# Causal mask of a transformer block added by trimmed 32-row products instead of a GpSimd selection

## What was changed

The mask product is cut up. The old one multiplies the 128-row identity with a 128 x 256 mask. The new one has four steps of four products; step i adds the mask of 32 rows of the diagonal block, from 32-row operands, to the columns where that strip has masked entries only: 256, 192, 128 and 64 columns for the two diagonal blocks together. Each product uses one row group and adds to one head's bank. It is used for all scores by query and, as `SELECTED` is empty, for all scores by key; GpSimd's `causal` and its 12 calls are gone. TensorE gets more fillers (products of 128 x 512 whose result is not used): 6 among the first modulation products, and 11 instead of 3 later on, beside the 16 at the start that stay. All engines' lists are ordered anew, and some steps change engine: magnitudes of weight chunks 1 and 2, the shift copies of batches 0 and 1, one copy of weighed heads in each batch and the first `modulated1` go from VectorE to ScalarE, among others; `values_out` of batch 0, `modulated1` of batch 1, `modulated2` of batch 0 and the shift copy of batch 2 are among those that go the other way; some squares go from ScalarE to GpSimd.

```diff
-SELECTED = (1, 2, 3)
+SELECTED = ()
...
-        maskq = consts[:, P:3 * P]
-        maskk = consts[:, 3 * P:5 * P]
-        select = consts[:, 5 * P:5 * P + NQUAD * P].rearrange("p (u n) -> p u n", u=NQUAD)
+        unit = consts[:, P:3 * P - ROWS]
+        above = consts[:, 3 * P - ROWS:4 * P - ROWS]
+        below = consts[:, 4 * P - ROWS:5 * P - ROWS]
+        select = consts[:, 5 * P - ROWS:].rearrange("p (u n) -> p u n", u=NQUAD)
...
# GpSimd's list: for batches 1, 2, 3 and the four steps u
-            pool.wait_ge(exps_done, 10)
-            causal(1, 0).then_inc(causal_done, 1)
...
+            def one_row(rows, i):
+
+                return unit[rows, P - ROWS * (i + 1):2 * P - ROWS * (i + 1)]
+
+            def diagonals(blocks):
+
+                return blocks.rearrange("p (a n) -> p a n", n=P)
...
# modulation(n, at)
+                        if n == 0 and (j, t) != (1, CT - 1):
+                            keep_warm(2, NBANKS - 1)
...
# scores_by_query(b, u, at, at2)
-                for g in range(4):
-                    last = mm(to[g][:, P:HW], ident16, maskq, start=False, stop=True)
+                for i in range(4):
+                    n = P - ROWS * i
+                    for g in range(4):
+                        rows = slice(ROWS * g, ROWS * (g + 1))
+                        last = mm(diagonals(to[g][:, P:HW])[:, :, P - n:P], one_row(rows, i), above[rows, 0:n].unsqueeze(1)
+                                  .to_broadcast([ROWS, 2, n]), start=False, stop=(i == 3))
...
# scores_by_key(b, u, at, at2)
                 if b not in SELECTED:
-                    for g in range(4):
-                        last = mm(to[g][:, 0:T], ident16, maskk, start=False, stop=True)
+                    for i in range(3, -1, -1):
+                        n = ROWS * (i + 1)
+                        for g in range(4):
+                            rows = slice(ROWS * g, ROWS * (g + 1))
+                            last = mm(diagonals(to[g][:, 0:T])[:, :, 0:n], one_row(rows, i), below[rows, P - n:P].unsqueeze(1)
+                                      .to_broadcast([ROWS, 2, n]), start=False, stop=(i == 0))
...
# VectorE's list
-            magnitudes(1).then_inc(magnitudes_done, 1)
...
# ScalarE's list
+            magnitudes(1).then_inc(magnitudes_act, 1)
...
# TensorE's list
+            keep_warm(2, 2)
             scores_by_query(1, 1, 2, 4).then_inc(scores_by_query_done, 1)
...
             scores_by_query(1, 2, 2, 4).then_inc(scores_by_query_done, 1)
+            pe.wait_ge(exps_done, 2)
+            keep_warm(6, 0)
             scores_by_query(1, 3, 0, 6).then_inc(scores_by_query_done, 1)
...
+            turn_heads(0, 1, 3).then_inc(turn_heads_done, 1)
+            pe.wait_ge(divided_done, 1)
             keep_warm(3, 2)
...
# constants on the host
-    masked = np.where(np.arange(P)[None, :] > np.arange(P)[:, None], np.float32(MASKED), np.float32(0.0))
+    row, col = np.arange(P)[:, None] % ROWS, np.arange(2 * P - ROWS)[None, :]
+    unit = (col == P - ROWS + row).astype(np.float32)
+    above = np.where(col[:, :P] > row, np.float32(MASKED), np.float32(0.0))
+    below = np.where(col[:, :P] < P - ROWS + row, np.float32(MASKED), np.float32(0.0))
...
-    consts = np.concatenate([ident, masked, masked, masked.T, masked.T, select.reshape(P, -1)], 1).astype(bf16)
+    consts = np.concatenate([ident, unit, above, below, select.reshape(P, -1)], 1).astype(bf16)
```

More of the change, by code:

```diff
@@ L596, in _ @@
-            weight_signs(0).then_inc(weight_signs_done, 1)
+            act.wait_ge(group_scale_done, 1)
+            spread_scales(0).then_inc(spread_scales_done, 1)
+            act.wait_ge(gate_rows_done, 1)
+            gate_rows_out(6).then_inc(gate_rows_out_done, 1)
             act.wait_ge(wraw_in[1], 16)
             weights_bf16(1).then_inc(weights_bf16_done, 1)
+            act.wait_ge(project_v_done, 2)
+            values_out(1, 7).then_inc(values_out_act, 1)
+            act.wait_ge(weights_bf16_done, 2)
@@ L612, in _ @@
-            values_out(1, 7).then_inc(values_out_act, 1)
-            act.wait_ge(inverse_deviation1_done, 4)
-            normalized1(3).then_inc(normalized1_done, 1)
-            spread_scales(0).then_inc(spread_scales_done, 1)
+            magnitudes(2).then_inc(magnitudes_act, 1)
+            act.wait_ge(scores_by_key_done, 1)
+            exps(0, 0, 0, 0).then_inc(exps_done, 1)
+            exps(0, 0, 1, 6).then_inc(exps_done, 1)
             act.wait_ge(group_scale_done, 2)
             spread_scales(1).then_inc(spread_scales_done, 1)
-            act.wait_ge(scores_by_key_done, 1)
@@ L989, in _ @@
+            maxima(0, 0, 0, 4).then_inc(maxima_done, 1)
+            maxima(0, 0, 1, 6).then_inc(maxima_done, 1)
+            dve.wait_ge(weights_bf16_done, 1)
+            magnitudes(0).then_inc(magnitudes_dve, 1)
+            dve.wait_ge(magnitudes_dve, 1)
+            group_scale(0).then_inc(group_scale_done, 1)
             dve.wait_ge(scores_by_query_done, 2)
             maxima(0, 1, 0, 0).then_inc(maxima_done, 1)
-            maxima(0, 1, 1, 6).then_inc(maxima_done, 1)
-            dve.wait_ge(weights_bf16_done, 1)
@@ L1103, in _ @@
             signed(2).then_inc(signed_done, 1)
+            dve.wait_ge(h2_high_done, 1)
+            h2_low(0).then_inc(h2_low_done, 1)
             dve.wait_ge(signed_done, 3)
             less_weights(nc.vector, 2).then_inc(less_weights_done, 1)
+            dve.wait_ge(project_out_done, 2)
+            dve.wait_ge(biased_x_done, 2)
+            residual(1, 4).then_inc(residual_done, 1)
+            dve.wait_ge(scores_by_query_done, 9)
+            maxima(2, 0, 0, 0).then_inc(maxima_done, 1)
+            maxima(2, 0, 1, 2).then_inc(maxima_done, 1)
+            dve.wait_ge(residual_done, 2)
+            moments2(1).then_inc(moments2_done, 1)
+            dve.wait_ge(scores_by_query_done, 10)
+            maxima(2, 1, 0, 0).then_inc(maxima_done, 1)
+            maxima(2, 1, 1, 4).then_inc(maxima_done, 1)
             dve.wait_ge(less_weights_done, 3)
@@ new lines, in _ @@
+            heads_out(3, 0, 0).then_inc(heads_out_dve, 1)
+            dve.wait_ge(scores_by_query_done, 11)
+            maxima(2, 2, 0, 2).then_inc(maxima_done, 1)
+            maxima(2, 2, 1, 4).then_inc(maxima_done, 1)
+            dve.wait_ge(hidden_high_done, 2)
+            hidden_low(nc.vector, 0, 1).then_inc(hidden_low_dve, 1)
+            dve.wait_ge(silus_done, 4)
+            hidden(0, 3, 6).then_inc(hidden_done, 1)
+            dve.wait_ge(h2_high_done, 2)
+            h2_low(1).then_inc(h2_low_done, 1)
@@ new lines, in _ @@
+            dve.wait_ge(scores_by_query_done, 12)
+            maxima(2, 3, 0, 0).then_inc(maxima_done, 1)
+            maxima(2, 3, 1, 2).then_inc(maxima_done, 1)
+            dve.wait_ge(maxima_done, 24)
+            split_maxima(2).then_inc(split_maxima_done, 1)
+            dve.wait_ge(silus_done, 5)
+            dve.wait_ge(hidden_low_dve, 1)
+            dve.wait_ge(squares_pool, 1)
+            hidden(1, 0, 6).then_inc(hidden_done, 1)
+            dve.wait_ge(scores_by_query_done, 13)
+            maxima(3, 0, 0, 2).then_inc(maxima_done, 1)
@@ new lines, in _ @@
+            maxima(3, 0, 1, 4).then_inc(maxima_done, 1)
+            dve.wait_ge(hidden_high_done, 3)
+            hidden_low(nc.vector, 0, 2).then_inc(hidden_low_dve, 1)
+            dve.wait_ge(silus_done, 6)
+            dve.wait_ge(hidden_low_dve, 2)
+            dve.wait_ge(squares_act, 1)
+            hidden(1, 1, 0).then_inc(hidden_done, 1)
+            dve.wait_ge(scores_by_query_done, 14)
+            maxima(3, 1, 0, 2).then_inc(maxima_done, 1)
+            dve.wait_ge(square_sums_done, 1)
@@ new lines, in _ @@
+            mean_squares(0, 5).then_inc(mean_squares_done, 1)
+            maxima(3, 1, 1, 6).then_inc(maxima_done, 1)
+            dve.wait_ge(turn_max_done, 3)
+            shift_out(2, 4).then_inc(shift_out_dve, 1)
+            dve.wait_ge(silus_done, 7)
+            dve.wait_ge(hidden_low_dve, 3)
+            hidden(1, 2, 0).then_inc(hidden_done, 1)
+            dve.wait_ge(scores_by_query_done, 15)
+            maxima(3, 2, 0, 2).then_inc(maxima_done, 1)
+            maxima(3, 2, 1, 6).then_inc(maxima_done, 1)
@@ L1509, in _ @@
+            project_qk(0, 1, 3).then_inc(project_qk_done, 1)
+            pe.wait_ge(values_out_dve, 1)
             pe.wait_ge(maxima_done, 1)
-            turn_x(1, 2).then_inc(turn_x_done, 1)
-            project_qk(0, 1, 3).then_inc(project_qk_done, 1)
+            scores_by_query(0, 1, 0, 4).then_inc(scores_by_query_done, 1)
             pe.wait_ge(wmod_in[1], 16)
-            pe.wait_ge(maxima_done, 3)
-            modulation(1, 0).then_inc(modulation_done, 1)
-            pe.wait_ge(heads_out_act, 2)
@@ L1516, in _ @@
-            pe.wait_ge(modulated1_act, 1)
-            pe.wait_ge(maxima_done, 4)
-            scores_by_query(0, 2, 2, 6).then_inc(scores_by_query_done, 1)
-            project_qk(1, 0, 1).then_inc(project_qk_done, 1)
```

(176 more changed lines are left out.)

936 lines of the change are left out of this document (351 added, 585 removed).

## What the kernel has to compute

```python
def reference(x, w_attn, b_attn, w_proj, b_proj, w_gate_up, w_down, c, wmod):
    sa, ca, ga, sb, cb, gb = six rows of silu(c) @ wmod          # per batch
    ga, gb = sign(ga) * max(|ga|, 0.25), sign(gb) * max(|gb|, 0.25)
    h = layernorm(x) * (1 + ca) + sa
    q, k, v = split(h @ w_attn + b_attn)                         # 16 heads of 16
    att = softmax(where(causal, q @ k.T / 4, -inf))
    x = x + ga * ((att @ v) @ w_proj + b_proj)
    h = (layernorm(x) * (1 + cb) + sb)
    gate, up = split(h @ ternary(w_gate_up).T)
    x = x + gb * (rms_norm(silu(gate) * up) @ ternary(w_down).T)
    return x
```

## Where the time went without the edit

| | |
|---|---|
| time, median of 3 runs | 173.36 us (173.24 to 174.03) |
| the profiled execution | 172.18 us, span 170.5 us |
| mean granted TensorE clock | 0.975 |
| busy: TensorE products | 160.5 us (94%) |
| busy: TensorE weight loads | 133.0 us |
| busy: VectorE | 126.1 us (74%) |
| busy: ScalarE | 104.4 us (61%) |
| busy: GpSimd | 81.5 us (48%) |

### Profiler output for the unedited kernel

The page is one execution under the profiler, slowest core; times in us unless marked ns, Lnnn a source line. Parts: engine busy times, 40 slices in busy tenths (PEclk is TensorE's granted clock), DMA queues, the critical chain, the costliest instruction groups (busy, mean ns, idle before and its releaser), DMA issues.

```text
span 170.5 us, 4097 instructions
## 1 busy us (share of the span) xinstructions
PE 160.5 (94%) x1739; PEld 133.0 (78%) x1739; DVE 126.1 (74%) x219; ACT 104.4 (61%) x159; POOL 81.5 (48%) x88
## 2 busy tenths in 40 slices
PE   7979999988998897999999999999999999999991
PEld 2647898566666675889988989788786899998991
DVE  2180799989999997899959889755474677685553
ACT  3204999997776844995789112679574263884800
POOL 5236000097039989705347755655335202576911
PEclk9957999999999999999999999999999999999997
DMA  5999930000510000000000000000001001000011
GB/s 137 382 349 385 381 117 0 2 4 0 206 48 4 0 4 0 4 0 0 0 4 2 0 4 0 0 4 0 4 4 63 4 0 62 0 4 0 0 62 62
DMA packets 7113, 9.80 MB, mean 57 GB/s; under 512 B 820, under 2 KB 5812, under 8 KB 6968
## 3 DMA queue, kind: packets, MB, share of 16 engines
q1 hardware_dynamic: 6392, 9.18, 15.5%
q10 hardware_dynamic: 704, 0.37, 0.7%
HBM read 8.50 MB, written 1.06 MB: 56 GB/s over the span
## 4 chain that ended last, share of the span: by engine, by line
PE 80%; DVE 14%; issue 3%; ACT 1%; DVEq 0%; ACTq 0%
PE PS L1428 16%; PE PS L1335 9%; PE PS L1437 6%; PE PS L1398 5%; PE PS L1353 5%; PE PS L1418 5%; PE PS L1343 4%; PE PS L1358 4%; DVE nparts L878 4%; PE PS L1289 4%; PE PS L1319 4%; PE PS L1376 4%; PE PS L1298 2%; DVE wmask L238 2%; PE PS L1447 2%
## 5 line engine op out<-in xcount | busy, mean ns | idle before, releaser
L1428 PE MATMUL PS<-h2p,wguT 128*128 128x256 f32 x256 | 33.6, 287 | 0.3 <-DVE hb L920 0.3
L878 DVE TENSOR_REDUCE nparts<-PS 128x6 f32<-128x768 f32 x32 | 28.6, 950 | 6.9 <-PE PS L1358 6.9
L1428 PEld LDWEIGHTS PS<-h2p,wguT 128*128 128x128 f32 x256 | 31.5, 191 | 0.6 <-DVE hb L920 0.5
L518 ACT ACTIVATE probs<-PS 128x768 f32<-128x768 f32 x32 | 24.0, 810 | 7.1 <-PE PS L1385 4.4
L301 POOL TENSOR_SCALAR_AFFINE_SELECT probs<-probs 128x1024 f32<-128x1024 f32 x12 | 14.7, 1229 | 10.4 <-ACT probs L518 10.4
L534 ACT ACTIVATE sg<-PS 128x512 f32<-128x512 f32 x16 | 9.4, 593 | 15.7 <-PE PS L1428 15.6
L322 POOL TENSOR_TENSOR hsq<-hsq 128x512 f32<-128x512 f32 x11 | 15.1, 1377 | 7.4 <-ACT hsq L544 6.9
L1335 PE MATMUL PS<-hT,wqk 128*128 128x256 f32 x64 | 16.8, 413 | 0.0
L920 DVE TENSOR_TENSOR hb<-sg,PS 128x512 f32<-128x512 f32 x16 | 10.8, 685 | 7.6 <-ACT sg L534 7.4
L279 POOL TENSOR_TENSOR rstd<-vareps,expo 128x2 f32<-128x2 f32 x8 | 5.6, 704 | 20.1 <-DVE nmean L825 19.8
L1335 PEld LDWEIGHTS PS<-hT,wqk 128*128 128x128 f32 x64 | 13.0, 208 | 2.2 <-issue 0.3
(11 more groups left out here) (123 smaller groups left out, 336.9 us busy)
## 6 DMA issues: line engine op xcount, KB each, us to landing
wraw<-in_w_gate_up SPq DMA_DIRECT2D x2, 1024.0 KB, 10.1
xs<-in_x SPq DMA_DIRECT2D x4, 256.0 KB, 6.3
wmod_sb<-in_wmod SPq DMA_DIRECT2D x1, 1024.0 KB, 11.1
wraw<-in_w_down SPq DMA_DIRECT2D x1, 1024.0 KB, 13.1
gate<-gates SPq DMA_DIRECT2D x1, 1024.0 KB, 6.0
out_x<-ob SPq DMA_DIRECT2D x8, 128.0 KB, 1.8
wmod_sb<-in_wmod SPq DMA_DIRECT2D x1, 512.0 KB, 4.4
wqk<-in_w_attn SPq DMA_DIRECT2D x1, 512.0 KB, 5.3
```

The source lines that it names most:

```text
L518: return nc.scalar.activation(probs[:, u, 2 * h:2 * h + 2, :], two_banks(at)[:, :, 0:HW], ACT.Exp, scale=SCALE)
L878: return nc.vector.tensor_reduce(nparts[b % 2][:, u, 2 * h:2 * h + 2, :], two_banks(at)[:, :, 0:HW].rearrange("p a (k n) -> p a k n", n=P) ...
L1428: last = mm(bank(at + g)[:, i * T:(i + 1) * T], wguT[:, n % CT, col:col + P], h2p[:, n // CT, n % CT, :], start=(n == 0), stop=(n == 2 * C ...
```

## On the chip

Run time went up by 4.1%.

The changed kernel is slower. It took 177.64 us (median of 4 runs, 177.44 to 177.81), the kernel before 173.30 us on the same chip: 4.3 us more, or 1.025 by the medians. The ratio of the compared runs is 1.041 (95% interval 1.036 to 1.047). The two differ because the ratio goes by the quicker runs of the kernel before, whose time varies with how long TensorE's clock is halved in it (on one chip 169.2 to 171.4 us in three runs, at a mean clock of 0.99 to 1.00, and 172.5 to 173.4 us in four, at 0.97 to 0.98). The profiled execution of the changed kernel took 177.66 us, span 175.8 us.

The account below looks back on a forecast made before the run. TensorE was taken to bound most of the kernel, busy 79.9 of 80 us from 70 to 150 us. Masks 2.4 us, less 1.8 for the orders and 1.0 for the clock, gave -0.4 us: 173.0 us, range 169.8 to 176.6.

Parts of the forecast that it names:

- VectorE sheds about 2 us of work before 70 us, and with TensorE's idle time this gives 1.8 us back: Before 70 us: VectorE sheds two magnitudes and two head copies, takes a value copy back; with 3.4 us idle, gain 1.8 us.
- The selections held up no TensorE wait, so taking them from GpSimd frees little: GpSimd's list: its selections held up no long TensorE wait, so dropping them frees little; no size given.
- A trimmed mask costs 0.45 us, 0.11 us a step: TensorE's score masks: each of the new mask's four steps takes 0.11 us although its columns shrink, 0.45 us a mask.
- Each of the 20 old masks that is replaced saves 0.15 us: Replaced full-height masks: 0.54 us plus 0.06 for one switch less, minus 0.45, saves 0.15 us each, 3 us in all.
- The middle, where TensorE is always busy, gets 2.4 us longer by masks: From 70 to 150 us: added key-score masks cost 3.6 us, replaced masks save 1.2 us, so 2.4 us longer.
- Early fillers may keep the clock up, 1 us: From 10 to 20 us: fillers among the modulation products may keep up the granted clock, 0.74 before; estimated gain 1 us.
- The strongest way to the other side was that fillers cost and relief goes unused, 176.8 us: Whole kernel: fillers neither lift the clock nor fit waits, VectorE's relief unused; 2.4 plus 1 us stand, 176.8 us; slower: 0.35.

## Review

### Why the prediction was wrong

The forecast was 173.0 us, about no change, with 176.6 us as the upper end. Measured were 177.64 us, against 173.30 us for the kernel before.

**The main cause.** GpSimd's biased inputs (gate times bias, added to x) moved into the time in which TensorE waits for VectorE, and instructions of the two engines held each other. In the changed kernel six VectorE operations between 41 and 53 us took 4.9 us longer than the same operations at their shortest in the trace, two of them 1.2 us where 0.18 to 0.19 is the least. TensorE waited 2.0 us for their result, and its granted clock, 1.00 before the wait, was 0.57 from 53 to 57 us: its lower level of 1.2 GHz for most of that stretch. With the biased inputs cut to 8 of 256 channels, and nothing else changed, the kernel took 174.8 us, against 172.5 us for the kernel before on that chip: 2.0 us of the 4.3 us are gone by these distances, 2.9 us by the times as they stand, the wait is down to 0.6 us and the half clock is gone. With the biased inputs computed in full but in GpSimd's old order it took 176.1 us, 0.7 to 1.5 us less, which the times alone do not set clear of the noise; in its trace the wait is down to 0.6 us too, the half clock is gone, and the first turn of the attention output `y` comes 2.8 us earlier. There the two operations at 41 to 44 us were still held, by 1.9 us, at no cost; what costs are the holds from 46 to 53 us, 3.7 of the 4.9 us.

By the Trainium skill ("SBUF — State Buffer", section "Who interferes with whom") VectorE and GpSimd share a pair of SBUF ports, and whichever issues first "gets the shared pair for the whole instruction", while the other blocks; a VectorE instruction with two SBUF inputs contends with a GpSimd one that reads SBUF, and so can a copy, cast or tensor_scalar, but not a reduction. The trace agrees: the held operation that starts at 41.47 us ends at 42.44, the GpSimd one at 42.41, and the reduction over SBUF at 39.16 us kept its 2.28 us though GpSimd multiplied beside it from 40.34 us. GpSimd was held in turn, 2.78 us for an instruction of 0.72.

**Step by step.**

- *VectorE sheds about 2 us of work before 70 us, and with TensorE's idle time this gives 1.8 us back.* This is the step that failed. VectorE's busy time from 20 to 70 us fell only from 47.6 to 46.9 us, since held operations filled what was shed, and TensorE's idle time there rose from 3.4 to 7.4 us. By the first turn of the attention output `y` the changed kernel is 3.8 us late where a gain was forecast. The sum counted operations by their usual length and did not ask what stood beside them.
- *The selections held up no TensorE wait, so taking them from GpSimd frees little.* True as far as it went. But GpSimd had the gates 9 us earlier (40.3 against 49.4 us), since the new orders of TensorE and ScalarE had the gate rows copied out at 24.2 instead of 33.4 us, and its biased inputs had been moved forward in its list, so this work came earlier and met VectorE's. When GpSimd's other work would run, and beside what, was not asked.
- *A trimmed mask costs 0.45 us, 0.11 us a step.* Mis-sized: it takes 0.27 us. The 0.17 us read for four products of 128 columns was mostly the switch to full-height products; without a switch they take 0.06 us.
- *Each of the 20 old masks that is replaced saves 0.15 us.* Right on the average of the busy middle, where the eight query-score steps became 1.3 us shorter together, but for the wrong reason, as both the new mask and the switches were mis-sized. A step went from 1.24 or 1.31 to 1.15 us ahead of full-height products, and from 1.41 to 1.03 us ahead of 32-row ones.
- *The middle, where TensorE is always busy, gets 2.4 us longer by masks.* Right in sign and too large: between the first scores of batch 2 and its gate products the changed kernel loses 1.1 us more. Worked out from the trace: 8 key masks at 0.27 us less 8 savings of 0.16 us is 0.9 us. All 12 added key masks together are worth 1.6 to 2.1 us (without them the changed kernel took 175.6 us, the kernel before 172.9 us on that chip). The mask change alone, on the old orders, took 174.2 us against 172.9, and by the compared runs' ratio of 0.996 (0.989 to 1.002) is the same.
- *Early fillers may keep the clock up, 1 us.* The clock part held in the profiled run: 1.00 from 10 to 20 us instead of 0.74, and the first scores start at 15.9 us instead of 16.8 with a transposition already done. The gain was not kept, as VectorE's list sets the time of what follows.
- *The strongest way to the other side was that fillers cost and relief goes unused, 176.8 us.* The size was near, though above the forecast's own upper end, and the mechanism was not: the clock was lifted, and without six of the fillers the kernel took 177.9 us.

**What stays open.** With the biased inputs cut down, 2.3 us to the kernel before on the same chip remain. Of the 2.4 us by which the profiled span is longer than before, about 1.3 us arise behind the first scores of batch 2, of which the masks would explain most (0.9 us by the sum above). The rest, about 1.1 us at that point, was not isolated. ScalarE's late exponentials look an unlikely source: with GpSimd's old order and the exponentials moved forward the kernel took 176.1 us as without the move, and the next key-score step started only 0.16 us earlier, held by VectorE; but part of that run's products then ran at half clock, so a small gain may be hidden. Differences of about 1 us between these runs are uncertain, since the changed kernel was not timed beside them, and since the kernel before itself took 169.2 to 173.4 us on one chip, at a mean granted clock of 1.00 and 0.98.

### What to carry to other kernels

Before an engine's list is shortened or its input made earlier, ask where its remaining work will land and beside what: here GpSimd had its input 9 us earlier and its list in another order, and so worked beside the VectorE operations that TensorE waited for. In a trace, compare the same instruction at its usual and at its longest duration and look at the other engine in that moment; a busy engine can be a held one. If delaying the intruder wins little, take its work away in an experiment before the theory is dropped: holding GpSimd back until the maxima were split took 177.0 us and only moved the collision, leaving most of its work out took 174.8 us.

### What the runs showed of the hardware

- Sixteen 32-row products, four at a time on four row groups, with 16 weight loads, took 0.27 us, 17 ns each; their columns (640 a group) at 2.4 GHz, the granted level there (1.00), make 0.27 us too. The Trainium skill ("TensorE: Matmul & The Clock Gate", section "Wait — 56ns, not 53.3ns?") states that start to start never drops below about 25 ns; here the mean over products on different row groups was below it, and the measurement decides.
- Going from 32-row to full-height products cost about 0.11 us (0.17 against 0.06 us for the same four products).
- The fillers among the first products do not secure the early clock. With them in place, the first eight projection products took 1.89 us in the profile of the changed kernel and 3.45 us in that with small biased inputs, whose orders are the same; the granted clock from 10 to 20 us was 1.00 and 0.83:

```profile
11.34 3.45 PE L1322 MATMUL PS<-hT,wqk 128*128 128x256 f32 x8
```
